# Attention and mixture of experts in one kernel: a first expert tile loaded after ten token tiles, and expert tiles of 282 computed rows in loads of 288

### What does this kernel compute?

```python
x = x + jnp.tanh(g_xattn[0]) * xattn(_layernorm(x), ctx, ctx, mask)   # 16 heads, 77 keys
x = x + jnp.tanh(g_ffn[0]) * ffn(_layernorm(x))                       # x: 2 x 1024 x 256, f32

def _moe_forward(x, gate_w, wg, wu, wd):      # 8 experts, 2 a token, inner width 1024
    logits = x_flat @ gate_w.T
    top_v, top_i = jax.lax.top_k(logits, K)
    probs = jax.nn.softmax(top_v)
    combine = jnp.einsum('tk,tke->et', probs, one_hot)
    def body(acc, ws):
        wge, wue, wde, we = ws
        hidden = jax.nn.silu(x_flat @ wge.T) * (x_flat @ wue.T)
        return (acc + we[:, None] * (hidden @ wde.T), None)
```

### What was edited?

A first tile of expert 0 is loaded after the sends of ten token tiles. If those hold fewer than 288 rows of expert 0, its later rows and its count are moved up by the shortfall (short), so that the first 288 places are what the ten tiles and the padding fill. Expert tiles are computed at 282 rows (94 partitions of 3), while loads and padding stay at 288 rows and the additions into the output at 96 partitions. The ranks and counts of the last group go to other PSUM banks, the tables of tile counts are worked out within the first expert tile, and the first loads of weights ahead are issued at its end.

```diff
 TC = 96
-TR = CH * TC
-REGION = NTOK + TR
+TU = 94
+TR = CH * TU
+LR = CH * TC
+REGION = NTOK + LR
+FIRST_TILES = 10
-SENT = [2 * (NG - 2) * GT * 16, 2 * GT * 16, 2 * GT * 16]
+SENT = [2 * FIRST_TILES * 16, 2 * (NT - FIRST_TILES) * 16]
@@ SyncE
             for b in range(B):
+                if b == B - 1:
+                    sp.wait_ge(rows_sent[0], SENT[0])
+                    load_rows(0, 0)
                 sp.wait_ge(x2_done, (b + 1) * TPB)
                 sp.dma_start(out_v[:, b, :, :], x_all[:, b * TPB:(b + 1) * TPB, :]).then_inc(out_init, 16)
...
-            for n in range(2):
-                sp.wait_ge(rows_sent[n], SENT[n])
             sp.wait_ge(rows_there, 1)
-            sp.wait_ge(rows_there, sp.value_load(need_i[0:1, 0:1], min_val=1, max_val=2))
-            sp.sem_inc(sp_go, 1)
-            load_rows(0, 0)
-            sp.wait_ge(rows_there, 2)
             sp.wait_ge(tab_done, 1)
             load_rows(TR, 1)
@@ GpSimd
             send(2 * GT)
+            send(2 * GT + 1)
             scale(NT - 2, 0)
-            send(2 * GT + 1)
             scale(NT - 1, 1)
@@ ScalarE
+            for k in range(KC):
+                upper_x(0, k)
             chances(NG - 1)
...
-                    if load and i in (3, 5, 7):
+                    if load and not first and i in (3, 5, 7):
                         next_weight(split[0], (i - 3) // 2)
+                if load and first:
+                    act.wait_ge(xt_ps, 2 * KC)
+                    for k in range(3):
+                        next_weight(split[0], k)
@@ TensorE
-            def ranks(j):
+            def ranks(j, bank, early=False):
...
+                if early:
+                    for n in range(FIRST_TILES % GT + 1):
+                        pe.matmul(bank[:, E_COL:E_COL + NE], lhsT=ones_b[:, :], rhs=sel[:, n - 1, :] if n else cum[:, :],
+                                  start=(n == 0), stop=(n == FIRST_TILES % GT))
...
-            ranks(NG - 1)
+            rows_t(0, True)
+            ranks(NG - 1, ps[4])
...
-                    if i == 2 and not first:
+                    if i == 2 and first:
+                        pe.wait_ge(counts_read, 1)
+                    elif i == 2:
...
-            rows_t(0, True)
             pe.wait_ge(split_lo, 6)
-            pe.wait_ge(xt_lo, 1)
             expert_tile(0, 0, 1, True)
@@ VectorE
-            read_ranks(NG - 2)
+            read_ranks(NG - 2, ps[2])
+            step(dve.tensor_scalar(short[:, :], ps[2][:, E_COL:E_COL + 1], -1.0, float(LR), ALU.mult, ALU.add))
+            settle()
+            step(dve.tensor_scalar(short[:, :], short[:, :], 0.0, None, ALU.max))
+            dve.wait_ge(rank_read, NG - 1)
+            settle()
+            step(dve.tensor_scalar(rank[:, FIRST_TILES % GT:GT, 0:1], rank[:, FIRST_TILES % GT:GT, 0:1], short[:, 0:1], None,
+                                   ALU.add))
+            step(dve.tensor_scalar(region0[:, 0:1], region0[:, 0:1], short[:, 0:1], None, ALU.add))
+            settle()
             place_rows(NG - 2)
...
             choose(NG - 1)
-            read_ranks(NG - 1)
-            ... (need, need_i, place_rows, counts)
             for k in range(KC):
                 lower_x(0, k)
-            ... (the tables)
+            read_ranks(NG - 1, ps[4])
+            dve.wait_ge(rank_ps, NG + 1)
+            place_rows(NG - 1)
+            dve.tensor_copy(cnt_f[:, :], ps[5][:, 0:NE]).then_inc(counts_read, 1)
+
+            def tables():
+                dve.wait_ge(counts_read, 1)
+                step(dve.tensor_scalar(cnt_f[:, 0:1], cnt_f[:, 0:1], short[:, 0:1], None, ALU.add))
+                ... (the same steps for the tables, from cnt_f)
+                dve.sem_inc(xs_free, 1)
+                dve.wait_ge(out_init, 32)
+                take_meta(0)
+                step(dve.memset(idx[0:TC, :], 2 * NTOK))
+                step(dve.memset(y[0:TC, :, :], 0.0))
+                settle()
...
-                    if i == 0 and not first:
+                    if i == 0 and first:
+                        tables()
+                    elif i == 0:
                         y_back(t)
```

More of the change, by code:

```diff
@@ L51 @@
 R_COL = 320
+E_COL = R_COL + GT * NE
 def has(t, back):
@@ L60, in moe_block @@
     out_rows = out.rearrange("b s d -> (b s) d")
-    xs = nc.dram_tensor("xs", [DUMMY + TR, ROW], F32, kind="Internal").ap()
+    xs = nc.dram_tensor("xs", [DUMMY + LR, ROW], F32, kind="Internal").ap()
     with ExitStack() as ctx:
@@ L95, in moe_block @@
         slot = sb("slot", [P, 2, NT], I32)
-        need = sb("need", [P, 1])
-        need_i = sb("need_i", [P, 1], I32)
+        short = sb("short", [P, 1])
+        cnt_f = sb("cnt_f", [P, NE])
         early = ctx.enter_context(ExitStack())
@@ L199, in moe_block @@
         out_init = sem("out_init")
-        rows_sent = [sem(f"rows_sent{n}") for n in range(3)]
+        rows_sent = [sem(f"rows_sent{n}") for n in range(2)]
         early_pads = sem("early_pads")
@@ L207, in moe_block @@
         dve_go = sem("dve_go")
-        sp_go = sem("sp_go")
         pool_c = sem("pool_c")
@@ L263, in moe_block @@
         rows_there = sem("rows_there")
+        counts_read = sem("counts_read")
         tab_done = sem("tab_done")
@@ L296, in tile_of @@
         def tile_of(row):
-            return xs[bass.ds(row, TR), :].rearrange("(p c) r -> p c r", c=CH)
+            return xs[bass.ds(row, LR), :].rearrange("(p c) r -> p c r", c=CH)
         pads = pad_rows[0:TC, :].unsqueeze(1).to_broadcast([TC, CH, ROW])
@@ L340, in _, with load_rows @@
                 for i in range(1, MIN_TILES):
-                    sp.dma_start(tile_of(e * REGION + i * TR), pads).then_inc(early_pads, 16)
+                    sp.dma_start(tile_of(e * REGION + i * LR), pads).then_inc(early_pads, 16)
+            def load_rows(row, t):
+                if not isinstance(t, int) or t > 0:
+                    sp.wait_ge(xs_free, t + 1)
+                sp.dma_start(xs_t[0:TC, :, :], tile_of(row)).then_inc(in_xs, 16)
             for b in range(B):
+                if b == B - 1:
+                    sp.wait_ge(rows_sent[0], SENT[0])
+                    load_rows(0, 0)
                 sp.wait_ge(x2_done, (b + 1) * TPB)
@@ L487, in send @@
                                             xrow[:, k, t, :], None)\
-                        .then_inc(rows_sent[max(0, t // GT - (NG - 3))], 16)
+                        .then_inc(rows_sent[0 if t < FIRST_TILES else 1], 16)
             def scale(t, u):
@@ L735, in _ @@
                 copy_rows(t, t % 2)
-            chances(NG - 1)
             def upper_x(t, k):
@@ L741, in upper_x @@
                 act.copy(xt[:, 0, k, :], ps[6 + k][:, 0:TR]).then_inc(xt_hi, 1)
+            for k in range(KC):
+                upper_x(0, k)
+            chances(NG - 1)
             def silu(t, i):
@@ L772, in weigh @@
                 act.wait_ge(added, before * (16 * CH))
-                act.activation(y[0:TC, 2, :], ps[7][0:TC, 0:D], ACT.Copy,
-                               scale=meta[0:TC, bass.ds(META * t + 2, 1)]).then_inc(y2_act, 1)
+                act.activation(y[0:TU, 2, :], ps[7][0:TU, 0:D], ACT.Copy,
+                               scale=meta[0:TU, bass.ds(META * t + 2, 1)]).then_inc(y2_act, 1)
             def expert_tile(t, before, split=None, load=False):
@@ L805, in expert_first @@
                 expert_tile(before + 1, before, (e, u) if split else None, load)
-            for k in range(KC):
-                upper_x(0, k)
             expert_tile(0, None, (0, 0), True)
@@ L907, in ranks @@
                 flat = sel[:, :, :].rearrange("p t e -> p (t e)")
-                pe.matmul(ps[2][:, R_COL:R_COL + GT * NE], lhsT=tri[:, :], rhs=flat, start=True, stop=True)
+                if early:
+                    for n in range(FIRST_TILES % GT + 1):
+                        pe.matmul(bank[:, E_COL:E_COL + NE], lhsT=ones_b[:, :], rhs=sel[:, n - 1, :] if n else cum[:, :],
+                                  start=(n == 0), stop=(n == FIRST_TILES % GT))
+                pe.matmul(bank[:, R_COL:R_COL + GT * NE], lhsT=tri[:, :], rhs=flat, start=True, stop=True)
                 for n in range(1, GT):
-                    pe.matmul(ps[2][:, R_COL + n * NE:R_COL + GT * NE], lhsT=ones_b[:, :],
+                    pe.matmul(bank[:, R_COL + n * NE:R_COL + GT * NE], lhsT=ones_b[:, :],
                               rhs=flat[:, 0:(GT - n) * NE], start=False, stop=True, skip_group_check=True)
-                pe.matmul(ps[2][:, R_COL:R_COL + GT * NE].rearrange("p (t e) -> p t e", t=GT), lhsT=ones_b[:, :],
+                pe.matmul(bank[:, R_COL:R_COL + GT * NE].rearrange("p (t e) -> p t e", t=GT), lhsT=ones_b[:, :],
                           rhs=cum[:, :].unsqueeze(1).to_broadcast([P, GT, NE]),
@@ L959, in values, with rows_t @@
                 mm.then_inc(o_ps, 1)
+            def rows_t(t, first=False):
+                if first:
+                    pe.wait_ge(in_xs, 16 * (t + 1))
+                else:
```

(64 more changed lines are left out.)

### Where does the old version spend its time?

One profiled execution on the slowest core, in us unless ns is written; L12 is line 12 of the kernel. 1 busy time (PEld: TensorE's weight loads), 2 busy tenths in 40 slices (PEclk: granted clock), 3 DMA queues, 4 the chain that ended last, 5 costly groups with the idle time before them and its releaser, 6 DMA issues.

```text
span 532.7 us, 10825 instructions
## 1 busy us (share of the span) xinstructions
PE 480.4 (90%) x3439; PEld 445.2 (84%) x3440; DVE 325.6 (61%) x816; ACT 264.9 (50%) x586; POOL 203.6 (38%) x207
## 2 busy tenths in 40 slices
PE   1988989999998299999999999999999999999970
PEld 0555777787787199999999999999999999999960
DVE  4695776786876366466467467468458458444440
ACT  2445576566565264364465465455355355443430
POOL 6396544558776651124124024024033033033032
PEclk9999999999999679999999999999999999999995
DMA  8930000009011439226226225225325320120111
GB/s 275 341 122 1 1 0 2 2 21 355 22 41 62 175 118 348 74 45 201 76 46 186 93 47 172 102 45 174 104 45 171 108 45 10 34 45 12 29 23 15
DMA packets 18977, 50.45 MB, mean 95 GB/s; under 512 B 3520, under 2 KB 11584, under 8 KB 15616
## 3 DMA queue, kind: packets, MB, share of 16 engines
q1 hardware_dynamic: 8288, 19.87, 11.0%
q10 hardware_dynamic: 3168, 19.82, 10.8%
q0 software_dynamic: 7488, 10.35, 9.9%
HBM read 33.94 MB, written 16.62 MB: 95 GB/s over the span
## 4 chain that ended last, share of the span: by engine, by line
PE 72%; DVE 8%; issue 7%; POOL 6%; DMA 2%; ACT 2%; DVEq 0%; POOLq 0%; SPq 0%; ACTq 0%
PE ps L1068 39%; PE ps L1078 19%; PE ps L957 3%; PE ps L921 3%; PE ps L1091 2%; PE ps L1056 2%; PE ps L873 2%; POOL xs L486 1%; DVE mx L1255 1%; POOL p_sb L472 1%; DVE s_sb L1240 1%; PE ps L892 1%; POOL x_all L518 1%; DMA x_all<-in_x 1%; PE ps L832 1%
## 5 line engine op out<-in xcount | busy, mean ns | idle before, releaser
L1068 PE MATMUL ps<-xt,w_hi 128*128 128x288 f32 x1024 | 199.4, 299 | 1.3 <-issue 0.7
L571 POOL DMA_INDIRECT out<-y,idx x48 | 74.9, 1560 | 240.3 <-DVE y L1472 232.3
L1068 PEld LDWEIGHTS ps<-xt,w_hi 128*128 128x128 f32 x1024 | 156.6, 190 | 1.8 <-issue 1.8
L1078 PE MATMUL ps<-ht,w_hi 128*128 128x288 f32 x512 | 120.2, 295 | 0.8 <-DVE ht L1458 0.8
L1068 PE MATMUL ps<-xt,w_lo 128*128 128x288 f32 x512 | 110.2, 297 | 0.0
L1453 DVE TENSOR_TENSOR hid<-sg,ps 128x288 f32<-128x288 f32 x128 | 57.9, 452 | 71.0 <-ACT sg L745 70.8
L745 ACT ACTIVATE sg<-ps 128x288 f32<-128x288 f32 x128 | 52.8, 412 | 94.4 <-PE ps L1068 94.3
L1078 PEld LDWEIGHTS ps<-ht,w_hi 128*128 128x128 f32 x512 | 88.4, 188 | 1.0 <-DVE ht L1458 1.0
L1068 PEld LDWEIGHTS ps<-xt,w_lo 128*128 128x128 f32 x512 | 82.8, 190 | 0.0
L1458 DVE TENSOR_TENSOR ht<-hid,ht 128x288 fp32r<-128x288 f32 x128 | 58.3, 456 | 39.0 <-ACT ht L749 36.9
L749 ACT CAST ht<-hid 128x288 fp32r<-128x288 f32 x128 | 55.5, 434 | 42.0 <-DVE hid L1453 42.0
(11 more groups left out here) (154 smaller groups left out, 601.5 us busy)
## 6 DMA issues: line engine op xcount, KB each, us to landing
w_raw<-in_wg_t ACTq DMA_DIRECT2D x6, 1024.0 KB, 4.9
w_raw<-in_wu_t ACTq DMA_DIRECT2D x6, 1024.0 KB, 4.8
w_raw<-in_wd_t ACTq DMA_DIRECT2D x6, 1024.0 KB, 5.1
xs_t<-xs SPq DMA_DIRECT2D x17, 297.0 KB, 2.9
xs<-pad_rows SPq DMA_DIRECT2D x12, 297.0 KB, 9.4
x_all<-in_x SPq DMA_DIRECT2D x4, 512.0 KB, 7.2
w_raw<-in_wg_t SPq DMA_DIRECT2D x2, 1024.0 KB, 6.1
w_raw<-in_wu_t SPq DMA_DIRECT2D x2, 1024.0 KB, 9.1
```

The lines of the kernel that those rows point to most:

```text
L571: pool.indirect_dma_start(out_rows, bass.IndirectOffsetOnAxis(ap=idx[0:TC, c:c + 1], axis=0), y[0:TC, c, :], None, bounds_check=NTOK - 1, ...
L1068: mm = pe.matmul(ps[2 * (i % 2) + m][:, 0:TR], lhsT=w[:, m, k * FI + i * P:k * FI + (i + 1) * P], rhs=xt[:, part, k, :], start=(k == 0 and ...
L1078: mm = pe.matmul(ps[4 + c][:, 0:TR], lhsT=w[:, 2, j * D + c * P:j * D + (c + 1) * P], rhs=ht[:, part, j, :], start=(j == 0 and part == 0 a ...
```

### What were the times without the change?

| | |
|---|---|
| median of three runs | 534.05 us |
| the profiled execution: own time, span | 534.25 us, 532.7 us |
| granted TensorE clock, mean | 0.975 |
| TensorE matmul busy | 480.4 us, 90% of the span |
| VectorE, ScalarE, GpSimd busy | 325.6, 264.9, 203.6 us |
| share of the chain that ended last: TensorE | 72% |
| gate/up matmuls (L1068), 128x288 | x1536 |
| down matmuls (L1078), 128x288 | x768 |

### What was expected?

Bounds: TensorE in the expert tiles; before them a chain of router, sends and row load. 534.05 - 5.8 (width) - 3.5 (transition, net) = 524.75, said 524.7 us; range 520.5 to 530.

### What happened to the run time?

The kernel now needs 1.4% less time.

| | before | after |
|---|---|---|
| median | 534.4 us (four runs) | 526.59 us (525.51 to 527.34, four runs) |
| ratio after/before | | 0.986, 95% interval 0.9846 to 0.9873 |
| profiled execution: own time, span | 534.25, 532.7 us | 525.51, 523.9 us |
| granted TensorE clock, mean | 0.975 | 0.977 |
| TensorE matmul busy | 480.4 us | 475.3 us |

The kernel is 7.8 us faster by the medians. The two profiled executions differ by 8.7 to 8.8 us, as the one after the change is the fastest of its four; 1.15 us of that is there before the change acts, as attention ran a little earlier in the later execution (the ten transposes of the earlier trace rows stand at 162.74 instead of 163.89 us).

A forecast was written before the change was run, and what follows sets the result against it.

The forecast's parts named there:

- The start: Between attention and first expert tile: load no longer waits for late sends, router ends last, first matmul near 182.4, 5.5 us earlier.
- The width: Expert tiles: six columns less worth 2.5 to 2.8 ns in each of 2304 matmuls, 5.8 us taken.
- the transition: From attention into the first expert tile: start 5.5 us earlier, about 2 us of stall given back, net 3.5 us.
- The rival that columns do not set the time of a matmul: Expert tiles: 132.5 ns is a floor that columns don't set; then about 530.5 us; no chance of its own given.
- a transpose of 128 columns: Expert tiles: with the same weight size it takes 0.11 us, so weight loads set no higher floor.
- if the tables had cost nothing: First expert tile: case where the tables cost TensorE nothing; forecast time 522.5 us.
- What is given back: First expert tile: tables take some 3.5 us between first and second product, stalling the matmuls of i = 3 about 2 us.
- The way to the other side: Expert tiles: an expert with 565 to 576 rows, or expert 0 over 564, adds a 20 us tile; near 544; slower 0.07.

### Why was the prediction right, and where it was off?

The prediction was 524.7 us, in a range of 520.5 to 530; measured were 526.59 us against 534.4 before. Direction and range held. The gain was put at 9.3 us and is 7.8. The main cause of the measured outcome is twofold. The six columns less in each of 2304 matmuls give 4.2 us by the medians, shown by the kernel with 288 computed rows and all else kept, 530.78 us, and 4.6 us by the length of a tile. The rest comes from a first expert tile that starts 5.8 us earlier, of which the first two tiles lose about 3 us again: 2.7 us are left by the two traces, 3.6 by the medians.

**The start.** The prediction said that the load would cease to be what ends last, that the router would take its place, and that the first matmul would come 5.5 us earlier. It came 5.8 us earlier, counted from a fixed piece of attention, right behind the router's one-hot sum. With the load put back behind twelve token tiles' sends the kernel took 530.08 us and the first matmul came 3.4 us later, so the early load is shown to be worth that. The other 2.4 us are read from the traces and were not separated by a run: a new order of sends and steps, and a register read that SyncE no longer makes.

**The width: the term that was mis-sized.** The prediction took a matmul to get shorter in proportion to its columns at the full clock, 2.5 ns, 5.8 us in all. In the steady stretch a tile went from 20.27 to 19.98 us, 2.0 ns a matmul or 4.6 us over 16 tiles, and the medians say 4.2. This is the greater part of the difference of 1.5 us between the forecast gain and the measured one; the transition, put at 3.5 us net, gave 2.7 by the traces and 3.6 by the medians. The rival that columns do not set the time of a matmul, 530.5 us, fell with the same run. Before, twelve gate/up matmuls took 1.58 to 1.62 us in the steady stretch, mostly 1.59 or 132.5 ns each; after the change they took 1.55 to 1.62 us, mostly 1.55 to 1.57, so the saving is uneven. No run here shows what else is in this time. The Trainium skill, TensorE: Matmul & The Clock Gate, section "Wait — 56ns, not 53.3ns?", has back-to-back matmuls at N/2.4 GHz plus about 2.5 ns when warm; by that, as an estimate, 288 columns would take 122.5 ns and six columns less would be worth 2.5 ns. The trace disagrees with both (132.5 and 2.0 ns at a granted clock of 1.00), and the trace decides.

Two figures of the prediction do not follow from its rows. It gave a transpose of 128 columns 0.11 us, but its row has ten in 1.29 us; the next work of TensorE starts 1.13 us after their start, and only from that does 0.11 come. And if the tables had cost nothing, its own terms give 522.75 us and not 522.5. Neither changes the forecast.

**What is given back.** The prediction took 2 us for the tables that VectorE now works out between the first and the second product. That wait is there, 1.15 us, but this step fails as an account of cost: with the tables moved ahead of the first product the wait went and the time was 526.09 us, 0.5 us less, which the spread does not tell from nothing, because TensorE then waited 1.85 instead of 0.42 us for the second tile's rows, 0.5 us of it by coming sooner and 0.9 because the rows landed later. The binding chain through the first tile is the last eight sends, their landing (3.05 us) and the second tile's load (2.85 us), and the prediction named nothing of it. This chain ends 2.9 us later than before, counted from the same piece of attention: 0.96 us because the sends begin later, and 1.98 us because the last three of them took 1.55 to 1.75 us to issue instead of 0.96. With the tables first and that load freed of the sends the kernel took 524.02 us; with the load freed, the tables left in place and the weight loads inside the tile, 524.55 us. Both leave out the rows of expert 0's second tile.

**What was not foreseen.** The three weight loads at the end of the first tile. Issued in a row they hold ScalarE (0.34, 0.61, 1.96 us) and cost TensorE 1.48 us. It looks like a blunder and is not: with the weight loads inside the first tile again the kernel took 530.71 us, as the second tile's rows landed 4.6 us later beside them and TensorE waited 4.9 us. That the same kernel with the second tile's load freed took 524.55 us shows the path. So the 3.05 us of waits (0.72 before) are 1.15 for the tables, 0.42 for the rows and 1.48 for the weight issues, in place of 2 us for the tables alone. The two traces put the whole loss at 3.1 us: 2.52 us more from the first matmul to the third tile, and the 0.58 us that two narrower tiles should have saved. The new waits are 2.3 us of it, 0.7 us longer at a granted clock of 0.50 is about 0.4, and 0.4 us stays open.

**The way to the other side.** A third tile for an expert with more than 564 rows did not come: the page still has 2304 matmuls.

### What carries over to other kernels?

When a phase is made to start earlier, ask at once what its second step needs: here the second tile's rows came from a chain of sends that ended 2.9 us later than before, and the gain of 5.8 us ran into it. A wait that has another gate close behind it can be worth little by itself (0.5 us here, within the spread); take the second gate away too, and also alone, to see which of the two pays (2.6 us with both, and 2.0 with the second gate gone and the weight loads moved). And weigh a transfer by who shares the DMA engines with it at that moment, not by its issuing engine: large prefetches belong behind the small load that the next tile waits for.

### What did the runs show of the hardware?

- A 297 KB row load took 2.85 us with no weight load beside it and 5.31 us beside 1 MB weight loads issued from another engine's queue; a send's landing went from 3.05 to 5.07 us. The Trainium skill, DMA: Bandwidth & Descriptors, section "Issuing engines are not separate DMA queues", says that DMAs of scalar, sync and GpSimd run on the same 16 engines and interleave; this trace agrees. The same section calls the time to initiate a DMA usually small relative to the DMA itself. That agrees with 0.34 us as a rule, against 4.8 to 5.7 us (medians of the changed kernel) from the issue of a 1 MB load to its landing; the third 1 MB load in a row, beside padding writes, took 1.96 us to issue.
- GpSimd's issues of the sends took 0.96 us by themselves and grew where VectorE's 128x1024 subtractions of two SBUF operands ran. The timeline of the change, GpSimd and VectorE:

```profile
188.76 0.96 POOL L485 DMA_INDIRECT xs<-big,slot  x1 [0.30 <-issue]
...
189.72 1.22 DVE L1501 TENSOR_TENSOR w_lo<-w_raw,w_hi 128x1024 fp32r<-128x1024 f32 x1
...
190.03 1.75 POOL L485 DMA_INDIRECT xs<-big,slot  x1 [0.30 <-issue]
...
191.58 1.22 DVE L1501 TENSOR_TENSOR w_lo<-w_raw,w_hi 128x1024 fp32r<-128x1024 f32 x1
```

  Before, the last eight issues (183.90 to 193.70 us) had all ended ahead of the first subtraction of weights in the expert phase at 193.91, and took 0.96 us each. With the expert tile started earlier the two overlap: the eight issues now end at 195.49, 11.78 us after the first began instead of 9.80. That the subtraction is what slows them is read from the overlap and was not tried in a run.
- With the weight loads inside the first tile TensorE waited 4.88 us for rows, and the granted clock was 0.50 (1.2 GHz) in the stretch from 204 to 208 us behind it; twelve matmuls then took 2.88 us instead of 1.60. After the waits of 1.15 and 1.48 us of the changed kernel it stayed at 1.00 (2.4 GHz).
